# Edge stage of a graph network: target rows added by accumulating gathers, and the first tile of every second pair split in two parts

### What does this kernel compute?

```python
# N = 3125 nodes of D = 256, E = 50000 edges sorted by dst, edge features of 16, HIDDEN = 512
h = jnp.maximum(_layernorm(x, axis=-1), 0.0)
# layer 0, with i_idx = src and j_idx = dst
node_i = node_features[i_idx]
node_j = node_features[j_idx]
msg_input = jnp.concatenate([node_i, node_j, edge_features], axis=-1)
h = jax.nn.relu(msg_input @ mW1 + mb1)
messages = h @ mW2 + mb2
aggregated = jax.ops.segment_sum(messages, i_idx, num_segments=node_features.shape[0])
update_input = jnp.concatenate([node_features, aggregated], axis=-1)
u = jax.nn.relu(update_input @ uW1 + ub1)
return node_features + (u @ uW2 + ub2)
# x = x + layer 0; then layer 1: three graph convolutions, out = segment_sum((h @ W)[src] * norm, dst) + b
```

### What was edited?

The bank of the second tile is copied to SBUF by ScalarE (`pre_b`), and an indirect DMA with an add (`compute_op=ALU.add`) puts the target rows of that tile onto the copy. VectorE's sum covers the first tile alone. The first tile's hidden rows are split in an upper and a lower float32r part in the even pairs, and stay one float32 product in the odd ones. Node products run 5 iterations behind the transposes, where they ran 3 behind.

```diff
--- before.py
+++ after.py
@@ -920,24 +920,27 @@
     with ExitStack() as stack:
         g = Names(nc, stack)
         LCS = 4
-        BR = 8
+        RA, RB, PRE = 4, 4, 5
+        LAG = 5
         GRP = 4
         QUADS = NT // LC
         OHQ = 4
-        WHOLE, SPLIT = 3, 2
+        SPLIT = 2
         rows = g.sb("rows", [P, LCS, LC, ROW])
         rows_i = rows[:, :, :, :].rearrange("p s t w -> p (s t w)").bitcast(I32).rearrange(
             "p (s t w) -> p s t w", s=LCS, t=LC)
         rows16 = rows[:, :, :, :].rearrange("p s t w -> p (s t w)").bitcast(BF16).rearrange(
             "p (s t w) -> p s t w", s=LCS, t=LC)
-        brow = g.sb("brow", [P, BR, HID])
+        brow = g.sb("brow", [P, RA, HID])
         oh = g.sb("oh", [P, OHQ, LC, P], F32R)
         oh_upper = oh[:, :, :, :].rearrange("p s t k -> p (s t k)").bitcast(BF16).rearrange(
             "p (s t k two) -> p s t k two", s=OHQ, t=LC, two=2)
         turned = g.sb("turned", [P, 2, 2 * P], F32R)
         turned_e = g.sb("turned_e", [EW, 2, 2 * P], BF16)
-        pre = g.sb("pre", [P, 2, 2 * HID])
-        whole = g.sb("hid_whole", [P, WHOLE, HID])
+        pre_a = g.sb("pre_a", [P, PRE, HID])
+        pre_b = g.sb("pre_b", [P, RB, HID])
+        upper_a = g.sb("hid_upper_a", [P, HID], F32R)
+        lower_a = g.sb("hid_lower_a", [P, HID], F32R)
         upper = g.sb("hid_upper", [P, SPLIT, HID], F32R)
         lower = g.sb("hid_lower", [P, SPLIT, HID], F32R)
         ub2 = g.sb("ub2", [P, D])
@@ -953,13 +956,17 @@
 
         cols_copied = g.sem("cols_copied")
         rows_in = [g.sem(f"rows_in{n}") for n in range(LCS)]
-        b_in = [g.sem(f"b_in{n}") for n in range(BR)]
+        a_in = [g.sem(f"a_in{n}") for n in range(RA)]
+        b_in = [g.sem(f"b_in{n}") for n in range(RB)]
         oh_ready = g.sem("oh_ready2")
         turn_done = g.sem("turn_done")
         turn_copied = g.sem("turn_copied")
         edge_done = g.sem("edge_done")
         pre_ready = g.sem("pre_ready")
+        b_copied = g.sem("b_copied_e")
         whole_ready = g.sem("whole_ready")
+        upper_a_ready = g.sem("upper_a_ready")
+        lower_a_ready = g.sem("lower_a_ready")
         upper_ready = g.sem("upper_ready")
         lower_ready = g.sem("lower_ready")
         node_done = g.sem("node_done")
@@ -999,17 +1006,28 @@
         @block.gpsimd
         def _(pool):
             nc.gpsimd.iota(iota_i[:, :], [[1, CW]], base=0, channel_multiplier=0).then_inc(ids_ready, 1)
-            for t in range(NT):
+            for p in range(PAIRS + RA):
+                added = p - RA
+                if added >= 0:
+                    pool.wait_ge(cols_copied, 2 * added // LC + 1)
+                    pool.wait_ge(b_copied, added + 1)
+                    nc.gpsimd.indirect_dma_start(
+                        pre_b[:, added % RB, :], None, dr.B,
+                        bass.IndirectOffsetOnAxis(ap=cols_i[:, 2 * added + 1, 1:2], axis=0),
+                        compute_op=ALU.add).then_inc(b_in[added % RB], 16)
+                if p >= PAIRS:
+                    continue
+                t = 2 * p
                 m, j = divmod(t, LC)
                 if j == 0:
                     pool.wait_ge(rows_in[m % LCS], 16 * (m // LCS + 1))
                     nc.gpsimd.tensor_copy(keep.cols[:, t:t + LC, :], rows[:, m % LCS, :, 0:2]).then_inc(cols_copied, 1)
-                if t >= BR:
-                    pool.wait_ge(pre_ready, (t - BR) // 2 + 1)
+                if added >= 0:
+                    pool.wait_ge(pre_ready, added + 1)
                 nc.gpsimd.indirect_dma_start(
-                    brow[:, t % BR, :], None, dr.B,
-                    bass.IndirectOffsetOnAxis(ap=rows_i[:, m % LCS, j, 1:2], axis=0)).then_inc(b_in[t % BR], 16)
-                w, k = divmod(t - 4 * LC - 1, 4 * LC)
+                    brow[:, p % RA, :], None, dr.B,
+                    bass.IndirectOffsetOnAxis(ap=rows_i[:, m % LCS, j, 1:2], axis=0)).then_inc(a_in[p % RA], 16)
+                w, k = divmod(p - 2 * LC, 2 * LC)
                 if k == 0 and 0 <= w < NW:
                     if w == 0:
                         pool.wait_ge(ub_in, 16)
@@ -1017,7 +1035,7 @@
                     nc.gpsimd.tensor_tensor(r, r, ub2[:, :], ALU.add).then_inc(ub_added, 1)
             pool.wait_ge(ub_added, NW)
             pool.wait_ge(cols_copied, QUADS)
-            pool.wait_ge(pre_ready, (NT - BR) // 2 + 1)
+            pool.wait_ge(pre_ready, PAIRS)
             nc.gpsimd.tensor_copy(col_f[:, 0, :], keep.cols[:, :, 0]).then_inc(col_ready, 1)
             nc.gpsimd.tensor_copy(col_f[:, 1, :], cols_i[:, :, 1]).then_inc(col_ready, 1)
 
@@ -1043,6 +1061,7 @@
                 pe.wait_ge(turn_copied, p + 1)
                 if p >= 2:
                     pe.wait_ge(pre_ready, p - 1)
+                    pe.wait_ge(b_copied, p - 1)
                 for n in range(2):
                     to = pE[p % 2][:, n * HID:(n + 1) * HID]
                     mm(to, turned_e[:, p % 2, n * P:(n + 1) * P], keep.we[:, :], start=True, stop=False)
@@ -1055,8 +1074,14 @@
                 q, j = divmod(2 * p, LC)
                 if p >= 2:
                     pe.wait_ge(sums_ready, p)
-                pe.wait_ge(whole_ready, p + 1)
-                mm(pN[p % 2][:, :], oh[:, q % OHQ, j, :].bitcast(F32), whole[:, p % WHOLE, :], start=True, stop=False)
+                if p % 2 == 1:
+                    pe.wait_ge(whole_ready, p // 2 + 1)
+                    mm(pN[p % 2][:, :], oh[:, q % OHQ, j, :].bitcast(F32), pre_a[:, p % PRE, :], start=True, stop=False)
+                else:
+                    pe.wait_ge(upper_a_ready, p // 2 + 1)
+                    mm(pN[p % 2][:, :], oh[:, q % OHQ, j, :], upper_a[:, :], start=True, stop=False)
+                    pe.wait_ge(lower_a_ready, p // 2 + 1)
+                    mm(pN[p % 2][:, :], oh[:, q % OHQ, j, :], lower_a[:, :], start=False, stop=False)
                 pe.wait_ge(upper_ready, p + 1)
                 mm(pN[p % 2][:, :], oh[:, q % OHQ, j + 1, :], upper[:, p % SPLIT, :], start=False, stop=False)
                 pe.wait_ge(lower_ready, p + 1)
@@ -1074,6 +1099,7 @@
             def turn_lists():
                 pe.wait_ge(col_ready, 2)
                 pe.wait_ge(pre_ready, PAIRS)
+                pe.wait_ge(b_copied, PAIRS)
                 for m in range(KT):
                     for q in range(2):
                         size = min(P, NT - m * P)
@@ -1098,18 +1124,18 @@
                 last.then_inc(lists_done, 1)
 
             pe.wait_ge(sums_ready, 1)
-            for i in range(PAIRS + 3):
+            for i in range(PAIRS + LAG):
                 if i < PAIRS:
                     turn(i)
                 if 0 <= i - 1 < PAIRS:
                     edge(i - 1)
-                if 0 <= i - 3 < PAIRS:
-                    node(i - 3)
+                if 0 <= i - LAG < PAIRS:
+                    node(i - LAG)
                 if i == PAIRS:
                     turn_degrees()
                 if i == PAIRS + 1:
                     turn_lists()
-                if i == PAIRS + 2:
+                if i == PAIRS + LAG - 1:
                     open_banks()
                     gather_first()
                 if i % GRP == 0 and 0 < i < PAIRS:
@@ -1117,7 +1143,30 @@
 
         @block.scalar
         def _(act):
-            for i in range(PAIRS + 2):
+            def relu_b(p):
+                act.wait_ge(b_in[p % RB], 16 * (p // RB + 1))
+                if p >= SPLIT:
+                    act.wait_ge(node_done, p - SPLIT + 1)
+                nc.scalar.activation(upper[:, p % SPLIT, :], pre_b[:, p % RB, :], ACT.Relu).then_inc(upper_ready, 1)
+
+            def relu_a(p):
+                act.wait_ge(pre_ready, p + 1)
+                if p % 2 == 1:
+                    nc.scalar.activation(pre_a[:, p % PRE, :], pre_a[:, p % PRE, :], ACT.Relu).then_inc(whole_ready, 1)
+                else:
+                    if p >= 2:
+                        act.wait_ge(node_done, p - 1)
+                    nc.scalar.activation(upper_a[:, :], pre_a[:, p % PRE, :], ACT.Relu).then_inc(upper_a_ready, 1)
+
+            def copy_b(p):
+                act.wait_ge(edge_done, p + 1)
+                if p >= RB:
+                    act.wait_ge(lower_ready, p - RB + 1)
+                nc.scalar.copy(pre_b[:, p % RB, :], pE[p % 2][:, HID:2 * HID]).then_inc(b_copied, 1)
+
+            for i in range(PAIRS + LAG):
+                if 0 <= i - LAG:
+                    relu_b(i - LAG)
                 if i < PAIRS:
                     act.wait_ge(turn_done, i + 1)
                     if i >= 2:
@@ -1125,17 +1174,10 @@
                     nc.scalar.activation(turned[:, i % 2, :], pT[i % 2][:, 0:2 * P], ACT.Copy,
                                          accum_out=keep.pair_deg[:, i:i + 1])
                     nc.scalar.copy(turned_e[:, i % 2, :], pT[i % 2][0:EW, 2 * P:4 * P]).then_inc(turn_copied, 1)
-                p = i - 2
-                if p >= 0:
```

(50 more changed lines are left out.)

### Where does the old version spend its time?

How to read it: one execution, slowest core, us unless ns; L and a number is a source line. 1 busy time by engine, 2 the same in 40 slices (tenths; PEclk the granted TensorE clock), 3 DMA queues, 4 the chain that set the end, 5 groups by cost and what they waited for, 6 DMA issues and landing times. The chain is left out here.

```text
span 2046.0 us, 34871 instructions
## 1 busy us (share of the span) xinstructions
PE 1825.3 (89%) x8984; PEld 1248.3 (61%) x8984; DVE 1546.4 (76%) x4663; ACT 798.5 (39%) x1975; POOL 1260.7 (62%) x1463
## 2 busy tenths in 40 slices
PE   4577777777499999999999998999979999999999
PEld 2345454444255555555555556777747888788887
DVE  7877777777589999999999988999978345435333
ACT  0122222222156655665566555666664112113000
POOL 2777777777788888888888858999979000000000
PEclk7676777777599999999999999999999999999999
DMA  5111111111176666666666686222235333243333
GB/s 162 35 56 53 57 51 57 58 58 58 53 202 192 197 195 195 195 196 195 196 193 197 195 174 170 73 73 71 73 104 173 93 123 124 94 130 117 109 108 110
DMA packets 181851, 254.03 MB, mean 124 GB/s; under 512 B 29516, under 2 KB 144905, under 8 KB 181658
## 3 DMA queue, kind: packets, MB, share of 16 engines
q0 software_dynamic: 47888, 126.25, 22.1%
q1 hardware_dynamic: 104840, 102.18, 16.1%
q10 hardware_dynamic: 28930, 23.35, 3.5%
HBM read 202.22 MB, written 49.37 MB: 123 GB/s over the span
## 5 line engine op out<-in xcount | busy, mean ns | idle before, releaser
L1009 POOL DMA_INDIRECT brow<-B_rows,rows x440 | 468.2, 1064 | 115.4 <-issue 58.0
L380 POOL DMA_INDIRECT src_list<-ring,ring_row x392 | 386.8, 987 | 161.1 <-issue 116.8
L1959 PE MATMUL pO<-F,y 128*128 128x512 f32 x1728 | 431.5, 404 | 6.1 <-DVE y L1770 4.6
L1959 PEld LDWEIGHTS pO<-F,y 128*128 128x128 f32 x1728 | 326.9, 190 | 80.6 <-DVE y L1770 5.4
L1330 POOL TENSOR_SCALAR src_oh<-iota,src_s 128x128 bf16<-128x128 bf16 x426 | 282.4, 681 | 32.2 <-PE pC L1475 15.9
L1059 PE MATMUL pNode<-hid_whole,oh 128*128 128x512 f32 x440 | 227.5, 599 | 4.1 <-DVE sums L1195 3.7
L1125 ACT ACTIVATE turned<-pC 128x256 fp32r<-128x256 bf16 x220 | 84.6, 385 | 278.0 <-PE pC L1038 278.0
L1346 DVE TENSOR_SCALAR dst_oh<-iota_cw,dst_s 128x458 bf16<-128x458 f16 x568 | 181.7, 371 | 3.6 <-PE pC L1475 3.4
L1475 PE MATMUL pC<-dst_oh,src_oh 128*128 128x458 bf16 x568 | 159.0, 361 | 20.9 <-SPq L1430 14.2
L1061 PE MATMUL pNode<-hid_upper,oh 128*128 128x512 f32 x220 | 175.5, 798 | 0.0
L824 PE MATMUL pP<-U,upto 128*128 128x182 bf16 x385 | 50.0, 282 | 136.6 <-DVE posf L587 136.6
(11 more groups left out here) (306 smaller groups left out, 3433.6 us busy)
## 6 DMA issues: line engine op xcount, KB each, us to landing
raw<-C_rows SPq DMA_DIRECT2D x54, 768.0 KB, 4.2
C_rows<-c_rows ACTq DMA_DIRECT2D x175, 114.5 KB, 1.7
raw_first<-C_rows SPq DMA_DIRECT2D x18, 768.0 KB, 4.3
rows<-src_list SPq DMA_DIRECT2D x110, 100.0 KB, 2.9
brow<-B_rows,rows POOLq DMA_INDIRECT x440, 3.8
U_parts<-part_u SPq DMA_DIRECT2D x25, 256.0 KB
B_rows<-bst SPq DMA_DIRECT2D x25, 256.0 KB, 2.1
src_list<-ring,ring_row POOLq DMA_INDIRECT x392
```

What stands on the lines that cost most here:

```text
L380: nc.gpsimd.indirect_dma_start(dr.src_list[:, :, :].rearrange("p t w -> (p t) w"), bass.IndirectOffsetOnAxis(ap=ring_row[:, k % RING, t:t ...
L1009: nc.gpsimd.indirect_dma_start(brow[:, t % BR, :], None, dr.B, bass.IndirectOffsetOnAxis(ap=rows_i[:, m % LCS, j, 1:2], axis=0)).then_inc( ...
L1959: last = mm(pO[m % 2][half][:, :], y[:, win, part, half * P:(half + 1) * P], F[:, n % FS, :], start=(win == 0 and part == 0), stop=False)
```

### What were the times without the change?

| | before |
|---|---|
| median of 3 runs | 2044.49 us |
| profiled execution | 2047.76 us, span 2046.0 us |
| granted TensorE clock, whole span | 0.92 |
| stretch 700 to 900 us: PE busy | 200.00 us, clock 1.00 |
| the same stretch: VectorE (DVE) | 186.35 us |
| the same stretch: ScalarE (ACT) | 120.67 us |
| the same stretch: GpSimd (POOL) | 164.57 us |
| the same stretch: DMA | share 0.69 of 16 engines, 196 GB/s |
| landing of a gather after its issue, 600 to 1100 us | 3.3 / 3.8 / 5.7 us (min, median, max) |

### What did the forecast say?

TensorE was taken to set the edge stage's pace of 2.95 us per pair, GpSimd close behind; GpSimd would then hold it at about 2.87. 220 x 0.09 is 19 us, less some 4 for lag, giving 2030 us, range 1998 to 2082.

### Faster or slower?

The edit cost 4.3% of the run time.

The changed kernel takes 2135.08 us (median of 8 runs, 2131.83 to 2139.39), the kernel before 2047.39 us (8 runs, 2042.91 to 2052.66): the ratio is 1.0428, with a 95% interval of 1.041 to 1.0445. It is 88 us slower. In the experiments each ratio is to runs of the kernel before taken beside them (median 2050.95 us, for the last one 2048.05); one of these, slow at 3001.94 us with a granted clock of 0.552, is left out.

The account below looks back on a forecast made before the run.

Parts of the forecast that it names:

- The step that failed: GpSimd, edge stage: four gathers at 1066 ns each, plus gaps and the columns' copy, cost 5.75 us, 2.88 per pair.
- the condition said beside it: GpSimd, edge stage: the pace falls to about 2.87 us only if the accumulating gather issues at the plain one's price.
- The rival that was named: Accumulating gather costs GpSimd 0.3 us more, or engines more than double: pace 3.15 us, 2088 us; slower overall had chance 0.34.
- That GpSimd is close behind TensorE: Edge stage before the change: TensorE sets the pace at 2.95 us per pair, GpSimd is close behind.
- The case that the sum described: Edge stage: accumulating gathers issue at the plain price, the pace falls to about 2.87 us, the kernel takes 2030 us.
- The forecast's gain: Edge stage: 220 x 0.09 is 19 us, less some 4 us to drain two more stages of lag.
- What the split saves TensorE: First tile's product: 0.4 us every second pair, 0.2 per pair; TensorE alone would pace 2.75 us, worth 45 us.
- VectorE and ScalarE do not bind: Edge stage: VectorE stays near 2.5 us per pair, ScalarE gains a 0.6 us copy and reaches about 2.4.
- The DMA engines: Edge stage: busy about 2.0 us per pair, some 0.9 one gather; at twice the time for an accumulating one, 2.9 us.

### Why was the prediction wrong?

The prediction forecast 2030 us, a gain, and the kernel lost 88 us.

- **The main cause.** An indirect DMA with an add holds GpSimd for 1639 ns on average (median 1552) where the plain one took 1066, and GpSimd had no time to give. Per pair of tiles that is 0.57 us more; the pace went from 2.97 to 3.39 us, and the edge stage grew by 91 us. With the add alone taken out and all else of the change kept (the target rows then overwrite the edge part of the second tile, which is left out of the sum), the kernel took 2017.6 us and the pace was 2.84 us. Work taken off GpSimd showed the same: with its 25 additions of the update bias moved to VectorE the kernel took 2120.9 us, 14 less, while the DMA engines' share rose from 0.83 to 0.87.
- **The step that failed** is the price of that instruction in GpSimd's sum: it took the plain gather's 1066 ns for both gathers of a pair, with the condition said beside it, and the accumulating one measured 1639. The rival that was named, 0.3 us more for the issue, a pace of 3.15 us and 2088 us, had the mechanism right and half the size (2.88 + 0.3 is 3.18 us, and the 2088 should have been 7 us more). Nothing in the trace before priced an accumulating DMA; with a term that can't be read, on an engine with no room, the likeliest case should not have assumed that it costs nothing extra.
- **That GpSimd is close behind TensorE** was too mild. The sum of 2.88 us per pair left out GpSimd's additions of the update bias. The trace before has them, 600 to 1100 us:

```profile
L1017 POOL TENSOR_TENSOR resid<-resid,ub 128x256 f32<-128x256 f32 x21 | 15.5, 738 | 0.4
```

  15.5 us over 169 pairs are 0.09 us, and 2.88 + 0.09 = 2.97 us is the pace before: GpSimd was as full as TensorE. The 45.1 us of idle time that the page of the profile put down to VectorE, 148 times, are 0.30 us each, the gap that is there without any wait as well; each of these gathers started at least 1.72 us after its buffer was free.
- **The case that the sum described** was nearly right: with plain gathers the pace was 2.84 us against 2.87 forecast, and 2017.6 us against 2030. That is luck in part: the records of GpSimd got shorter there (the copy of columns 288 ns, before 431), which more than paid for the forgotten additions. The forecast's gain was also some 2 us too large by its own numbers: from 2.95 to 2.87 us is 0.08 us per pair, and it took 0.09.
- **What the split saves TensorE** was priced at 0.45 us for two split products in place of 0.85 for the whole one, 0.2 us per pair. The product's price is right: in the kernel with plain gathers the two start 0.46 us before the next product. What it gives the time with plain gathers is not shown, as GpSimd was full both there (2.84 us per pair) and before (2.97) and no run had plain gathers without the split. With accumulating gathers it is worth nothing: with the first tile whole in every pair the kernel took 2137.1 us, against 2135.1. The two products and the next one, in the kernel with plain gathers:

```profile
900.33 0.39 PE L1081 MATMUL pNode<-hid_upper_a,oh 128*128 128x512 f32 x1
900.55 0.40 PE L1083 MATMUL pNode<-hid_lower_a,oh 128*128 128x512 f32 x1
900.79 0.39 PE L1085 MATMUL pNode<-hid_upper,oh 128*128 128x512 f32 x1
```

- **VectorE and ScalarE do not bind**: right. VectorE was busy 384.4 us over 147 pairs, 2.6 us per pair (forecast 2.5), ScalarE 335.2, 2.3 (forecast 2.4).
- **The DMA engines**: the forecast said that twice the time for the accumulate would bring them to 2.9 us per pair. Queue 0, which carries the gathers, was busy 76.6% of 500 us over 147 pairs, 2.61 us; with both gathers plain it was 64.6% over 177.5 pairs, 1.82 us or 0.91 us per gather. So an accumulate takes 1.70 us of the 16 engines, 1.9 times a plain gather. The factor was well sized and did not matter: with the accumulated bytes halved the share fell from 0.83 to 0.57, and the kernel took 2176 us. The Trainium skill, "DMA: Bandwidth & Descriptors", section "SDMA does more than copy", says that an add is an elementwise reduction of two streams inside the engine; the 1.9 times agree with a second stream to be read.
- **Landing times** are no cause: with one more iteration of lead between the accumulate and its use, and the first tile whole in every pair, ScalarE's wait for landings fell from 163.2 us to 1.9 and the kernel took 2142.9 us, against 2137.1 without that lead.
- **Not in the forecast at all**: GpSimd's records are longer beside VectorE instructions with both inputs in SBUF. Before the change 66 gathers without one beside them took 0.95 us on average, and 66 with more than 0.5 us of one took 1.36; in the changed kernel 16 accumulating gathers without one took 1.55 us and 65 with more than 0.8 us of one took 1.73. So the two instructions by themselves are at 0.95 and 1.55 us, and what VectorE does beside them seems to add to both. The kernel with half of the accumulated bytes, slower by 41 us, had such an instruction beside 59 of its 69 copies of columns (1.07 us each, the others 0.77). These are readings of traces; no run moved the VectorE instructions, and a longer record also has more beside it.

Why the issue is GpSimd's own time: the median was 1552 ns with rows of 2 KB and with rows of 1 KB, so it is not the transfer that holds it. It was there from the start, too, before any backlog: the fifth indirect DMA of the stage, the first that accumulates, shows 1.60 us and the four ahead of it 0.95 to 1.02, of which the last two stand here.

```profile
556.14 0.97 POOL L1027 DMA_INDIRECT brow<-B_rows,rows  x1 [0.16 <-issue]
557.42 0.95 POOL L1027 DMA_INDIRECT brow<-B_rows,rows  x1 [0.30 <-issue]
558.98 1.60 POOL L1014 DMA_INDIRECT pre_b<-B_rows,cols  x1 [0.61 <-issue]
```

The Trainium skill, "DMA: Bandwidth & Descriptors", section "SWDGE vs HWDGE vs iDMA", says that for DMAs issued from GpSimd a core of GpSimd computes the descriptors in software; an issue whose time did not change with the bytes agrees with that. The section "Anatomy of one DMA — SWDGE (gpsimd) path" of the same page calls descriptor generation small and gives most of a DMA's fixed time to the wait for the write's receipt. No run here shows that split; the record of the issue is 1.55 us beside 5.2 us from issue to landing. For a stream of accumulating gathers the measurement decides: these 1.55 us of each are on the pace, and the landing is not.

### What carries over to other kernels?

Handing a sum from VectorE to an accumulating gather doesn't take the work away: it moves it to GpSimd, at 0.57 us more per gather of 128 rows here, and to the DMA engines, at 0.8 us more. Before such a move, add up every instruction of GpSimd over the period, with the gap of 0.16 to 0.30 us ahead of each indirect DMA: if busy time and these gaps fill the period, the engine is full, whatever its busy share says and whomever the gaps are put down to; that its buffers were free well before each start confirms it. And a long wait for a landing doesn't name its cause; if the issuing engine never waits, look at what it issues, not at buffers and lag.

### What did the runs show of the hardware that was not expected?

- An indirect DMA of 128 rows with an add held GpSimd for 1552 ns (median), a plain one for 952 to 993 ns; row size made no difference to the median.
- The accumulate added 64 packets: queue 0 moved 61968 packets in the whole kernel after and 47888 before, for 220 accumulates.
- With the accumulated rows halved to 1 KB GpSimd's other records became longer (the copy of columns 1026 ns instead of 766) and the kernel 41 us slower. The longer records lay beside VectorE instructions with both inputs in SBUF (59 copies of 1.07 us, against 0.77 without); no run tested this as the cause.
- The copy that follows an accumulate on GpSimd has its record start 0.99 us (median) after the accumulate's start, inside its 1.55 us, so only 0.10 us per pair of the copies' time was added to the engine's busy time.
